# A state-space block on one core: convolution of the first batch on VectorE, gate projections behind delta

## What was changed

For the first batch alone: the projections "x" come first; VectorE makes the convolution of channel blocks 0 and 1 and of the first half of the tokens of block 2 (a multiplication and three multiply-adds per block, in tiles of `work`); TensorE makes the other three halves. TensorE no longer waits for the vectors and GpSimd's setup at its start, only before its first convolution. Delta's projection comes before B and C and before the gates; ScalarE applies SiLU to the gates straight from PSUM into four tiles of their own, and their stores, the B and C store and loads, and the load of the next x_feat get positions of their own. In all batches some table loads of ScalarE are written ahead of the wait that they stood behind.

```diff
+BY_VECTOR, BY_TENSOR = ((0, SEQ), (1, SEQ), (2, L)), 3
+X_FIRST, V_FIRST, RES_FIRST = (0, 0, 1, 1, 2, 2, 3, 3), (-1, -1, -1, -1, 7, -1, 7, 7), (58, 58, 59, 59, 60, 60, 60, 60)
+SILU_FIRST, RES_TAKE_FIRST = (8, 9, 10, 11), 3
+BC_FIRST, BCST_FIRST, LB_FIRST, LC_FIRST = 57, 59, (60, 61, 61, 62), (63, 63, 63, 63)
+XFEAT_FIRST, RESST_FIRST = 63, (64, 65, 66, 67)
+def first_or(nb, first, other):
+    return other if nb else first
...
-        tasks += [("x", nb, n) for n in range(8) if X_AT[n] == q]
+        tasks += [("x", nb, n) for n in range(8) if first_or(nb, X_FIRST, X_AT)[n] == q]
...
+        first_rows = work[:, WORK - 1, 0:QT]
+        first_gates = (s_std[:, :], big[:, 0, :], big[:, 1, :], oT[:, 1, :])
...
                 for n in range(DC):
...
+                    if ahead == RESST_FIRST[n]:
+                        sp.wait_ge(r_taken, 2 * n + 2)
+                        store_gates(0, n, first_gates[n], first_stored[n])
...
+                nb = 0 if ahead == XFEAT_FIRST else batch_at(ahead, XFEAT_AT)
+                if nb is not None and nb + 1 < BATCH and (nb or ahead == XFEAT_FIRST):
                     sp.wait_ge(r_ready, 8 * nb + 8)
                     load_x_feat(nb + 1)
...
-            pe.wait_ge(v_in_sem, 16)
             pe.wait_ge(w_in_sem, 16)
-            pe.wait_ge(pool_setup, 3)
...
+                    if kind == "v" and not made:
+                        pe.wait_ge(pool_setup, 3)
+                        made = True
...
             def deviations(mv, log, rstd, n, i):
+                table(LN_EXP)
                 act.wait_ge(mv, n + 1)
-                table(LN_EXP)
...
+                        if nb == 0 and pos == RES_FIRST[n] + RES_TAKE_FIRST:
+                            table(SILU)
+                            act.wait_ge(r_ready, n + 1)
+                            act.activation(first_gates[n // 2][:, (n % 2) * L:(n % 2) * L + L],
+                                           banks[:, BANK_OF["r", 0, n], :], ACT.Silu, bias=v("b_in", DC + n // 2),
+                                           scale=1.0).then_inc(r_taken, 1)
...
+                            if nb == 0 and m < 2:
+                                act.wait_ge(conv_step, TAPS * m + TAPS)
+                                act.activation(xi[:, 0, m, :], work[:, m, :], ACT.Silu, bias=v("b_conv", m), scale=1.0) \
+                                   .then_inc(xi_ready, 2)
+                                continue
...
-            dve.wait_ge(pool_setup, 3)
+            dve.wait_ge(v_in_sem, 16)
+            for m, end in BY_VECTOR:
+                dve.wait_ge(x_taken, 2 * m + 2)
+                dve.tensor_scalar(work[:, m, 0:end], xi[:, 0, m, 0:end], v("w_conv", m * TAPS + TAPS - 1), 0.0,
+                                  ALU.mult, ALU.add).then_inc(conv_step, 1)
+                for back in range(1, TAPS):
+                    dve.wait_ge(conv_step, TAPS * m + back)
+                    dve.scalar_tensor_tensor(out=work[:, m, back:end], in0=xi[:, 0, m, 0:end - back],
+                                             scalar=v("w_conv", m * TAPS + TAPS - 1 - back), in1=work[:, m, back:end],
+                                             op0=ALU.mult, op1=ALU.add).then_inc(conv_step, 1)
```

More of the change, by code:

```diff
@@ L175, in side_tasks @@
     if nb < BATCH:
-        tasks += [("x", nb, n) for n in range(8) if X_AT[n] == q]
-        tasks += [("v", nb, n) for n in range(8) if V_AT[n] == q]
-        tasks += [("r", nb, n) for n in range(8) if RES_AT[n] == q]
-        if q == BC_AT:
+        tasks += [("x", nb, n) for n in range(8) if first_or(nb, X_FIRST, X_AT)[n] == q]
+        tasks += [("v", nb, n) for n in range(8) if first_or(nb, V_FIRST, V_AT)[n] == q]
+        tasks += [("r", nb, n) for n in range(8) if first_or(nb, RES_FIRST, RES_AT)[n] == q]
+        if q == first_or(nb, BC_FIRST, BC_AT):
             tasks.append(("c", nb, 0))
@@ L297, in build @@
         res_stored = sem("res_stored")
+        first_stored = [sem(f"first_gates_stored{i}") for i in range(DC)]
         d_stored, u_stored = sem("delta_stored"), sem("u_stored")
@@ L306, in build @@
         pool_setup = sem("pool_setup")
+        conv_step = sem("first_conv_step")
         x_ready, x_taken, conv_ready, xi_ready = sem("x_ready"), sem("x_taken"), sem("conv_ready"), sem("xi_ready")
@@ L383, in load_u, with store_gates @@
                              .broadcast_to([GROUP, QUAD, SEQ])).then_inc(uq_in[slot], 16)
+            def store_gates(nb, n, gates, signal):
+                for c in range(QUAD):
+                    sp.dma_start(res_dram[nb % 2, n, c].rearrange("k p t -> p k t"),
+                                 gates[GROUP * c:GROUP * c + GROUP, :].rearrange("p (k t) -> p k t", k=QUAD)) \
+                      .then_inc(signal, 16)
             def load_s_quad(pair):
@@ L389, in load_s_quad @@
                     sp.wait_ge(y_stored[slot], 16 * (pair // 2))
-                sp.wait_ge(res_stored, 64 * (DC * b + m + 1))
+                if b:
+                    sp.wait_ge(res_stored, 64 * (DC * (b - 1) + m + 1))
+                else:
+                    sp.wait_ge(first_stored[m], 64)
                 sp.dma_start(s_quad[:, slot, :, :], res_dram[b % 2, m, c:c + 2].rearrange("c k p t -> (k p) c t")) \
@@ L443, in _ @@
                 ahead = t + PERIOD
-                if (t + SLD) % (2 * PHASE) == 0 and 0 <= (t + SLD) // (2 * PHASE) < 8 * BATCH:
+                if t == max(1, -SLD):
+                    load_s_quad(0)
+                if (t + SLD) % (2 * PHASE) == 0 and 1 <= (t + SLD) // (2 * PHASE) < 8 * BATCH:
                     load_s_quad((t + SLD) // (2 * PHASE))
@@ L476, in _ @@
                 if (f := batch_at(t, XRES_AT)) is not None:
+                    if f == 0:
+                        sp.wait_ge(first_stored[DC - 1], 64)
                     if f:
@@ L481, in _ @@
                 for n in range(DC):
[L482 to L488, removed]
+                    if ahead == RESST_FIRST[n]:
+                        sp.wait_ge(r_taken, 2 * n + 2)
+                        store_gates(0, n, first_gates[n], first_stored[n])
+                    if (nb := batch_at(ahead, RESST_AT[n])) is not None and nb:
+                        sp.wait_ge(res_ready, DC * (nb - 1) + n + 1)
+                        store_gates(nb, n, s_std, res_stored)
+                nb = 0 if ahead == XFEAT_FIRST else batch_at(ahead, XFEAT_AT)
+                if nb is not None and nb + 1 < BATCH and (nb or ahead == XFEAT_FIRST):
                     sp.wait_ge(r_ready, 8 * nb + 8)
                     load_x_feat(nb + 1)
-                if (nb := batch_at(ahead, BCST_AT)) is not None:
+                nb = 0 if ahead == BCST_FIRST else batch_at(ahead, BCST_AT)
+                if nb is not None and (nb or ahead == BCST_FIRST):
                     for j in range(PHASE):
@@ L497, in _ @@
                     for k in range(QUAD):
-                        sp.dma_start(bc_dram[:, QT * k:QT * k + QT], bc_rows[GROUP * k:GROUP * k + GROUP, :]) \
+                        sp.dma_start(bc_dram[:, QT * k:QT * k + QT], first_or(nb, first_rows, bc_rows)[GROUP * k:GROUP * k + GROUP, :]) \
                           .then_inc(bc_stored, 16)
                 for j in range(PHASE):
-                    if (nb := batch_at(ahead, LB_AT[j])) is not None:
+                    if ahead == LB_FIRST[j]:
+                        load_b(0, j)
+                    elif nb := batch_at(ahead, LB_AT[j]):
                         load_b(nb, j)
-                    if (nb := batch_at(ahead, LC_AT[j])) is not None:
+                    if ahead == LC_FIRST[j]:
+                        load_c(0, j)
+                    elif nb := batch_at(ahead, LC_AT[j]):
                         load_c(nb, j)
@@ L509, in _ @@
             sp.wait_ge(bc_stored, BATCH * 64)
-            sp.wait_ge(res_stored, BATCH * DC * 64)
+            sp.wait_ge(res_stored, (BATCH - 1) * DC * 64)
+            for n in range(DC):
+                sp.wait_ge(first_stored[n], 64)
         @block.tensor
@@ L658, in couple @@
                     mm.then_inc(f_ready, 1)
-            pe.wait_ge(v_in_sem, 16)
             pe.wait_ge(w_in_sem, 16)
-            pe.wait_ge(pool_setup, 3)
-            rest = False
+            rest = made = False
             for t in range(FIRST, END):
@@ L744, in _ @@
             act.activation(neg_a[:, :], vs("A"), ACT.Exp).then_inc(act_setup, 1)
-            act.wait_ge(pool_setup, 3)
+            made = False
             for t in range(FIRST, END):
@@ L814, in _ @@
                     for n in range(8):
-                        if pos == X_AT[n] + X_TAKE:
+                        if pos == first_or(nb, X_FIRST, X_AT)[n] + X_TAKE:
                             m, half = n // 2, n % 2
@@ L820, in _ @@
                     for n in range(8):
-                        if pos == RES_AT[n] + RES_TAKE:
+                        if nb and pos == RES_AT[n] + RES_TAKE:
                             act.wait_ge(r_ready, 8 * nb + n + 1)
```

(34 more changed lines are left out.)

## The program it belongs to

```python
xr = x @ W_in.T + b_in
xi, res = split(xr, 2)                     # 512 channels each, 16 states a channel
xi = silu(depthwise_conv(xi, W_conv, 4 taps, causal) + b_conv)
proj = xi @ W_x.T + b_x
delta = softplus(proj[..., :512]); B = proj[..., 512:528]; C = proj[..., 528:]
h_t = exp(delta * A) * h_(t-1) + delta * B * xi        # scan over 1024 tokens
y = sum_n(h * C) + xi * D
y = y * silu(res)                          # the gate
x = layernorm(x + y @ W_out.T + b_out)
x = layernorm(x + coupling(x))             # three cycles of a small GELU network
```

## Where the time went without the edit

| | us |
|---|---|
| median of 3 runs (lowest, highest) | 4123.83 (4119.0, 4126.39) |
| profiled execution: its own time | 4114.41 |
| profiled execution: span of the trace | 4112.6 |
| busy: GpSimd (POOL) | 3643.9 (89%) |
| busy: VectorE (DVE) | 3553.5 (86%) |
| busy: TensorE matmuls (PE) | 3486.1 (85%) |
| busy: ScalarE (ACT) | 2757.4 (67%) |

### Profiler output for the unedited kernel

One profiled execution on the slowest core, in us unless ns is written; L12 is line 12 of the kernel. 1 busy time (PEld: TensorE's weight loads), 2 busy tenths in 40 slices (PEclk: granted clock), 3 DMA queues, 4 the chain that ended last, 5 costly groups with the idle time before them and its releaser, 6 DMA issues.

```text
span 4112.6 us, 50404 instructions
## 1 busy us (share of the span) xinstructions
PE 3486.1 (85%) x18304; PEld 1587.4 (39%) x18304; DVE 3553.5 (86%) x2784; ACT 2757.4 (67%) x3282; POOL 3643.9 (89%) x1604
## 2 busy tenths in 40 slices
PE   6778988899898888988889898888989888897665
PEld 2224343343434334343443434334343443434232
DVE  0998989998989999899999999999998999989871
ACT  3555858668486776848678585866858677684742
POOL 1998989989899998989989898998989999898961
PEclk9889999999999999989999999999989999998878
DMA  4345364543636454463644536454363645436230
GB/s 145 135 135 184 128 197 137 187 146 122 225 110 202 137 170 149 133 225 109 201 137 142 189 130 203 140 183 149 117 220 115 197 139 171 148 120 226 98 100 26
DMA packets 329127, 629.90 MB, mean 153 GB/s; under 512 B 27440, under 2 KB 226096, under 8 KB 328624
## 3 DMA queue, kind: packets, MB, share of 16 engines
q1 hardware_dynamic: 328880, 626.67, 46.3%
HBM read 456.70 MB, written 169.87 MB: 152 GB/s over the span
## 4 chain that ended last, share of the span: by engine, by line
POOL 54%; issue 14%; DVE 13%; PE 8%; DMA 6%; ACT 5%; SPq 1%; DVEq 0%; POOLq 0%
POOL work L982 32%; POOL work L989 14%; DVE da L902 7%; DMA c_quad<-bc_scratch 3%; POOL oT L998 3%; POOL oT L997 3%; PE banks L569 3%; POOL soft L1004 2%; DVE work L902 2%; PE banks L590 2%; DVE work L910 2%; ACT L705 2%; DMA u_q<-u_scratch 1%; ACT da L758 1%; DMA u_scratch<-soft 1%
## 5 line engine op out<-in xcount | busy, mean ns | idle before, releaser
L982 POOL TENSOR_TENSOR work<-u_q,b_quad 128x1024 f32<-128x1024 f32 x1024 | 2396.7, 2368 | 117.8 <-DMA u_q<-u_scratch 111.9
L902 DVE TENSOR_TENSOR_SCAN da<-da,work 128x1024 f32<-128x1024 f32 x640 | 1462.6, 2285 | 177.7 <-ACT da L758 130.9
L758 ACT ACTIVATE da<-delta_q,neg_a 128x1024 f32<-128x1024 f32 x1024 | 1128.2, 1112 | 693.9 <-DVE work L910 465.4
L989 POOL TENSOR_TENSOR work<-work,c_quad 128x1024 f32<-128x1024 f32 x384 | 907.7, 2364 | 70.1 <-DVE work L902 69.1
L683 PE MATMUL y_sum<-work,v_all 128*32 128x256 f32 x8192 | 632.4, 417 | 387.0 <-POOL work L989 232.8
L902 DVE TENSOR_TENSOR_SCAN work<-da,work 128x1024 f32<-128x1024 f32 x384 | 866.0, 2276 | 36.6 <-ACT da L758 35.8
L910 DVE TENSOR_TENSOR work<-da,c_quad 128x1024 f32<-128x1024 f32 x640 | 782.1, 1222 | 38.2 <-DMA c_quad<-bc_scratch 17.8
L705 ACT ACT_TABLE_LOAD x561 | 719.8, 1283 | 41.7 <-DVE mean_var L875 18.9
L683 PEld LDWEIGHTS y_sum<-work,v_all 128*32 128x32 f32 x8192 | 215.2, 114 | 829.5 <-POOL work L989 297.0
L569 PE MATMUL banks<-xi,w_all 128*128 128x512 f32 x1024 | 475.3, 607 | 5.9 <-ACT big L729 4.7
L556 PE MATMUL banks<-xi,taps 128*128 128x512 f32 (+3 forms) x1024 | 467.3, 605 | 0.4 <-ACT xi L818 0.4
(11 more groups left out here) (73 smaller groups left out, 3146.9 us busy)
## 6 DMA issues: line engine op xcount, KB each, us to landing
delta_q<-delta_scratch SPq DMA_DIRECT2D x256, 512.0 KB, 4.7
u_q<-u_scratch SPq DMA_DIRECT2D x256, 512.0 KB, 6.3
res_scratch<-s_std SPq DMA_DIRECT2D x256, 128.0 KB, 3.2
b_quad<-bc_scratch SPq DMA_DIRECT2D x64, 512.0 KB, 5.8
delta_scratch<-delta SPq DMA_DIRECT2D x64, 512.0 KB, 2.8
u_scratch<-soft SPq DMA_DIRECT2D x64, 512.0 KB, 3.0
c_quad<-bc_scratch SPq DMA_DIRECT2D x64, 512.0 KB, 8.0
s_quad<-res_scratch SPq DMA_DIRECT2D x128, 256.0 KB, 4.5
```

The source lines that it names most:

```text
L758: act.activation(da[:, t % 2, :], delta_q[:, slot, :], ACT.Exp, scale=neg_a[:, t % PERIOD:t % PERIOD + 1]).then_inc(da_ready, 1)
L902: dve.tensor_tensor_scan(dst, da[:, t % 2, :], work[:, slot, :], 0.0, ALU.mult, ALU.add) \
L982: pool.tensor_tensor(work[:, slot, :], u_q[:, copied, :], b_quad[:, j, :], ALU.mult) \
L989: pool.tensor_tensor(work[:, un % WORK, :], work[:, un % WORK, :], c_quad[:, un % PHASE, :], ALU.mult) \
```

## On the chip

Faster: a run takes 0.71% less time than it did.

| | before | after |
|---|---|---|
| median, us (lowest, highest; runs) | 4123.01 (4119.0, 4126.39; 6) | 4094.73 (4087.83, 4096.96; 6) |
| ratio to before, 95% interval | | 0.9929 (0.9917 to 0.9941) |
| profiled execution: its own time, us | 4114.41 | 4096.96 |
| profiled execution: span, us | 4112.6 | 4095.2 |

The changed kernel is 28.3 us faster by the medians; the interval of the ratio, times 4123 us, is 24.3 to 34.2 us, so by the median the change is worth 0.7% of the kernel.

A forecast was written before the change was run, and what follows sets the result against it. The first batch's chain through GpSimd's setup and TensorE was taken to bound the loop's start, the loop itself GpSimd and VectorE. Sum: 4123.8 - 29.4 (earlier first product) - 1.3 (table load) = 4093 us, range 4083 to 4103.

The forecast's parts named there:

- The mechanism: First batch, before the loop: delta's matmuls start 37.7 us earlier on TensorE, 29.4 us remain at the first product.
- The start: TensorE's start: it begins when its own weights land, estimated at 9.3 us, 4.2 us earlier.
- the move of the gates: TensorE, first batch: the gates, 3.43 us a block, move behind delta, taking 13.8 us out ahead of it.
- the convolution's five halves: First batch: five of eight convolution halves at 3.4 us go from TensorE to VectorE, 17 us.
- the start of delta: TensorE, first batch: delta's matmuls start near 36.7 instead of 74.4 us, 37.7 us earlier.
- The four parts that the prediction names: Ahead of delta on TensorE: earlier start 4.2 us, gates 13.8 us, convolution halves 17 us, B and C 1.9 us.
- VectorE's convolution: First batch: VectorE's ten passes, estimated from 1.24 us a full one, end near 28 us, before TensorE's three halves (35 us).
- The term that was mis-sized: Before the first product: c_quad, issued near 62 us behind 3.5 MB, lands near 71 us; 29.4 of 37.7 us remain.
- The step that failed: Start of the loop: the first product comes at 71 instead of 100.4 us when c_quad lands; the loop merely shifts.
- The end: End of the kernel: ScalarE's table load, 1.28 us on the chain, hides in its idle time.
- the way to a slower end: Loop's first units: sixteen gate stores and x_feat's load hold up a SyncE queue, phases settle worse, 4130 us; slower 0.02.

## Afterwards

### Why the prediction was right

The forecast was 4093 us, 30.7 us under the kernel before; measured were 4094.73 us and 28.3 us, with 24.3 to 34.2 us as the interval. The mechanism was right and one of its terms too small by about a third: up to the start of the loop and at the end, the traces show 26.1 of the 30.7 us. That the medians come within 2.4 us of the forecast is in part luck, since they can't tell 26.1 from 30.7.

**The main cause.** The first batch has nothing to overlap with: until its delta is ready, no unit of the scan can run, and TensorE worked through projections, gates, convolution and B and C ahead of delta. The change takes 37.35 us out of that stretch: delta's matmuls start at 37.02 instead of 74.37 us. With five of the eight convolution halves put back on TensorE, delta started 17.6 us later and the kernel took 0.998 of the time of the kernel before (4110.13 us) instead of 0.9929; with the gates put back ahead of delta it started 12.9 us later and the kernel took 0.9955 (4100.86 us); with TensorE's old waits put back at its start it started 4.9 us later and the kernel took 0.9946 (4096.77 us), which by whole runs alone is not clear of the changed kernel. Those three add up to 35.4 us; the projection of B and C, which now stands behind delta too, took 1.93 us in the kernel before (it was not put back alone). Together that is 37.3 us, the 37.35 us measured.

**Terms that were right.** The start (9.3 us foreseen, 9.02 measured), the move of the gates (13.8 us foreseen, 13.73 us of matmuls), the convolution's five halves (17 us), and the start of delta (36.7 foreseen, 37.02 measured). The four parts that the prediction names, 4.2, 13.8, 17 and 1.9 us, add up to 36.9 and not to its 37.7 us; measured were 37.35. VectorE's convolution was foreseen to end near 28 us, ahead of TensorE's at 35 us; it ended at 27.9 us and TensorE's at 35.6, so it costs nothing. That estimate took 1.24 us for each of its passes; the multiplications took 0.76 us and the multiply-adds 1.31 us, and the two errors cancelled. The Trainium skill, VectorE: DVE Perf Modes, section "Mode 2×_2P — use both read ports for one tensor", says that a float32 tensor_scalar in SBUF runs at two results a cycle and an operation with a second tensor does not. This trace agrees: the full and the half multiplication took 0.76 and 0.48 us, so 0.55 ns an element, and the multiply-adds 1.31 and 0.77 us each, so 1.05 ns.

**The term that was mis-sized.** The prediction gave back 8.3 of the 37.7 us, with the first product (the first unit's scan times C, for which c_quad, the tile that C is loaded into, must have landed) at 71 us. It came at 74.58 us, 25.8 instead of 29.4 us ahead of the kernel before, so that 11.6 us were given back. B and C reached DRAM at 58.83 us (last store 3.67 us, where the kernel before needed 1.57 us), while loads of delta and u (delta times xi) were in flight; c_quad was issued at 64.2 instead of 62 us; and behind that issue it took 10.3 instead of 9 us. The 3.5 MB that the prediction put ahead of c_quad were there, but its 9 us are the time of those alone at 400 GB/s and leave out c_quad's own half MB. In the kernel before, x_feat (the next sequence's input, 1 MB), the B and C store and two quads of B were out of the way before u was stored, so that c_quad landed 10.6 us behind the landing of u's store; now it lands 22.2 us behind it. From 65.59 to 78.36 us the loads landed one behind the other, half a MB each 1.28 us: 410 GB/s. The Trainium skill, DMA: Bandwidth & Descriptors, section "Where 436 GB/s comes from", puts the ceiling of the ports into SBUF at 435 GB/s; 410 GB/s is near it, and the busy share of the DMA engines was 1.0 from 65 to 76 us. So this stretch is full, and fewer bytes in it help more than another order: with the gates ahead of delta and x_feat loaded early, the way from delta to the first product was 34.83 us against 37.60 with the gates ahead alone, while a B and C store issued 6 us earlier in the changed kernel gained 1.5 us there.

**The step that failed.** The prediction held that the landing of c_quad sets the start of the loop and that the rest shifts with it. In the changed kernel the chain of waits does go through c_quad, but x_feat landed at 73.28 us, only 1.28 us ahead of it, and the rule doesn't hold beyond that: with c_quad loaded ahead of x_feat the first product came 4.0 us earlier and the fifth da (ScalarE's exponential for the fifth unit) 0.5 us later. ScalarE takes the second batch's projections and gates ahead of the fifth da, TensorE makes them right behind the first product, and those need x_feat; the chain of waits of that run goes through x_feat's landing and not through c_quad's. Both landings count. In the changed kernel the fifth da was 24.86 us ahead of that of the kernel before; 0.9 us more than at the first product had gone, because the eight matmuls of the projections took 6.16 us, where the kernel before took 5.24. In the chains of waits of all eight profiled executions this step took 4.74 to 6.09 us, so the 0.9 us need not be the change's. TensorE's granted clock in that stretch of 10 or 11 us averaged 0.81 before and 0.73 after, and in the 6 us ahead, in which TensorE was almost idle, 0.50 in both, its lower level of 1.2 GHz of 2.4:

```profile
102.00:112.00 10.00, 10.00 (x33) 3.94 (x26) 7.80 (x5) 4.56 (x7) 10.00 (x5) 0.81 0.82 320
96.00:102.00 6.00, 0.35 (x4) 0.20 (x8) 3.93 (x3) 0.37 (x1) 4.81 (x3) 0.50 1.02 410
```

```profile
76.00:87.00 11.00, 11.00 (x33) 4.16 (x30) 8.85 (x5) 4.63 (x6) 10.33 (x5) 0.73 0.74 231
70.00:76.00 6.00, 0.14 (x4) 0.14 (x8) 1.42 (x2) 0.16 (x1) 6.00 (x4) 0.50 1.03 414
```

(The first fence is the kernel before, the second the changed one; each line gives the stretch, its length, busy time of TensorE, its weight loads, VectorE, ScalarE and GpSimd, the granted clock, the DMA share and GB/s.)

**The end.** ScalarE's table load, 1.28 us, left the chain: the logarithm now begins 0.02 us behind the statistics that it needs. 24.86 + 1.28 = 26.1 us is what the traces explain. The medians say 28.3, with 24.3 to 34.2 us as the interval: the same number as far as these runs can tell. The moved table loads were not put back alone, so their 1.28 us is read from the chain and not tested: all that follows the start of the last scan took 141.6 us before and 137.8 us after, but 137.7 to 140.8 us in the six experiments, all of which have the moved loads.

**What the loop does.** It shifts, as foreseen; the way to a slower end that the prediction named, gate stores and x_feat's load that hold up SyncE's queue and make the loop settle worse, does not show: the fifth scan starts 24.86 us ahead of that of the kernel before and the 25th, which in the changed kernel comes after all gate stores of the first batch, 24.87 us ahead, and the medians fell by no less than the start and the end explain. But one execution's loop is not as long as the next one's. From the start of the fifth scan to that of the last it took 3857.9 us in the profiled execution of before and 3869.1 us after, and with the six experiments 3858.2, 3865.4, 3862.4, 3864.7, 3863.5 and 3863.9 us, in no order that the edits explain; over all eight, a batch in the middle takes 242.6 to 247.3 us from one fifth scan to the next. The loop of the profiled execution of before happened to be the shortest of the eight, and its own time, 4114.41 us, lies 8.6 us under its median, while that of the changed kernel, 4096.96 us, lies 2.2 us over its own. That is why the two spans differ by 17.4 us and the medians by 28.3. What makes one batch longer than the next wasn't tried and stays open.

### What to carry to other kernels

A pipelined kernel's first batch runs unoverlapped, so its preparation is worth a schedule of its own: only what the first unit needs stands ahead, and an idle engine may do part of it by a method that would be too dear inside the loop. Ask at once what the work moved behind it collides with: here a third of the 37.4 us went back, most of it into a stretch of loads that was already full; one new order of them moved the wait from one buffer to the next, another gained 2.35 us. A gain of some 0.1% in a 4 ms kernel whose executions differ by 0.3% is read from the first hundred microseconds of the trace, and not from the difference of two spans; even there a step that no edit touched differed by up to 1.35 us from one execution to another, so a smaller gain is not shown by one trace of each kernel.

### What the runs showed of the hardware that was not expected

A full-length multiply-add of VectorE on three SBUF operands in float32 took 1.31 us, and a product with one operand in PSUM 1.22 us; a multiplication by a per-partition scalar took 0.76 us. Half a MB more ahead in a full queue delayed what stood behind by 1.28 us, whatever its form: the broadcasting loads of the quads of u, B and C and the plain one of x_feat (1 MB in 2.56 us) ran at the same 410 GB/s, though x_feat with nothing else in flight took 4.94 us from issue to landing.
